# Decoder layer on one core: attention weights laid out by partition and turned by the host, norm columns in one load, last block's copies before sums

### Which function is being tuned?

```python
x = x + attn(layernorm(x))                   # x: 32 x 64 x 256
x = x + xattn(layernorm(x), ctx_512)
x = x + ffn(layernorm(x))                    # 8 experts, top 2

def attn(x, ...):                            # 16 heads of 16
    q = layernorm(x, ln_q_g, ln_q_b) @ Wq + bq
    kv = layernorm(x, ln_kv_g, ln_kv_b) @ Wkv + bkv
    # scale, rotate, layernorm of each head with ln_h_g, ln_h_b
    a = softmax(qn @ kn.T / sqrt(16)) @ v
    return a @ Wo + bo

def xattn(hidden_q, kv_c, ...):              # 16 heads: K 128, D_C 64, D_CQ 192, R 64
    q_big = rope(einsum('bshk,hkq->bshq', (hidden_q @ Wq.T), w_kc_q))
    kv_r = rope(kv_c)
    q_r = einsum('bshq,hqr->bhsr', q_big, W_qr)
    k_r = einsum('bld,hdr->bhlr', kv_r, W_kr)
    attn = softmax(einsum('bhsr,bhlr->bhsl', q_r, k_r))
    ctx_c = einsum('bhsl,bld->bhsd', attn, kv_r)
    ctx = einsum('bhsd,hkd->bhsk', ctx_c, w_kc_kv)   # then heads side by side
    return ctx @ Wo.T
```

### What was edited?

The host hands over Wq and Wkv joined and by partition, both Wo, w_kc_q, w_kc_kv and the cross-attention's Wq by partition, and its Wo, W_qr and W_kr turned. Each is read by one load with long rows, straight into the tile that the folds read. The turning products, their copies and their waits are gone. The four norm vectors and the two of the heads (sixteen loads of 64 bytes before) come as one 128 x 10 array, whose load is issued first on ScalarE's queue. In the last block of the cross-attention `context_out` stands before `cross_sum`.

```diff
...
-        lncol = s1("lncol", [P, 4, KD])
-        hcol = s1("hcol", [P, 2])
+        columns = s1("columns", [P, 4 * KD + 2])
+        lncol, hcol = columns[:, 0:4 * KD].rearrange("p (n k) -> p n k", k=KD), columns[:, 4 * KD:4 * KD + 2]
...
-        wqr_s = s2("wqr_s", [HQ, XH, 2, XC])
-        wkr_s = s2("wkr_s", [XC, XH, XC])
-        wo_s = Space(nc, s2.at)("wo_s", [P, 2, XH * XK])
         wqrT = s2("wqrT", [XC, 8, 4 * HQ])
         wkrT = s2("wkrT", [XC, XH, XC])
         wkv_s = s2("wkv_s", [P, XH, XC])
-        woT = s2("woT", [P, 2, 4, D])
+        woT = s2("woT", [P, XH, D])
...
             def scores(c, pair):
                 p2 = c % 2
                 w.wait_ge(s_keys, 2 * c + 2)
-                w.wait_ge(s_oT, 8)
                 w.wait_ge(s_wp, 4)
                 w.wait_ge(s_ex, 4 * c + 2 * pair)
                 for q in range(4):
...
                     last = mm(e, bank[7][:, 0:D], cvT[:, k, :], wo1[:, k, :], k == 0, k == KD - 1)
                 last.then_inc(s_bias, 1)
 
-            def keys_T(n):
-                w.wait_ge(d_keys, 48)
-                bank2_free("kT", n)
-                if n < 8:
-                    for h in range(4):
-                        last = e.transpose(bank[2][0:XC, h * HQ:(h + 1) * HQ], wqr_s[:, (n // 2) * 4 + h, n % 2, :], ident[0:HQ, 0:HQ])
-                else:
-                    for h in range(8):
-                        last = e.transpose(bank[2][0:XC, h * 64:(h + 1) * 64], wkr_s[:, 8 * (n - 8) + h, :], ident[0:XC, 0:XC])
-                last.then_inc(s_kTp, 1)
-
             def keys_fold(n):
 
-                w.wait_ge(s_kT, 10)
+                w.wait_ge(d_keys, 32)
                 bank2_free("wk", n)
                 for g8 in range(8):
                     cols = slice(XC * g8, XC * (g8 + 1))
...
                               wq_s[:, 2 * hp + g, k * P:(k + 1) * P], wkc_s[:, 2 * hp + g, :].rearrange("p (t q) -> p t q", t=2), True, True)
                 last.then_inc(s_fps, 1)
 
-            def outputs_T(n):
-                w.wait_ge(d_outs, 32)
-                w.wait_ge(s_oT, n)
-                transposes(e, [(bank[3][:, (h * 2 + t) * P:(h * 2 + t + 1) * P], wo_s[:, t, (2 * n + h) * P:(2 * n + h + 1) * P])
-                               for h in range(2) for t in range(2)]).then_inc(s_oTp, 1)
-
             def outputs_fold(g):
                 w.wait_ge(s_crow, 1)
-                w.wait_ge(s_oT, 2 * g + 2)
+                w.wait_ge(d_outs, 32)
                 w.wait_ge(s_wp, g)
                 for q in range(2):
                     for h2 in range(2):
                         h, at = 2 * q + h2, 64 * (h2 ^ (g > 1))
-                        last = mm(e, bank[4][at:at + 64, q * D:(q + 1) * D], wkv_s[:, 4 * g + h, :], woT[:, g % 2, h, :], True, True)
+                        last = mm(e, bank[4][at:at + 64, q * D:(q + 1) * D], wkv_s[:, 4 * g + h, :], woT[:, 4 * g + h, :], True, True)
                 last.then_inc(s_wpp, 1)
 
             def first_norm_T(c):
...
 
             def weights():
                 w.wait_ge(d_cst, 16)
-                w.wait_ge(d_ln, 64)
+                w.wait_ge(d_ln, 16)
                 for n in range(2):
                     for k in range(KD):
                         last = e.tensor_scalar(bwide[:, n, k, :], C("ones"), lncol[:, 2 * n + 1, k:k + 1], None, ALU.mult)
                 last.then_inc(s_bwide, 1)
                 e.tensor_copy(onesr[:, :], C("ones"))
-                w.wait_ge(d_w1, 32)
+                w.wait_ge(d_w1, 16)
                 done = 0
                 for k in range(KD):
                     for n, lo, hi in ((0, 0, D), (2, D, 3 * D)):
...
                         rope_products(blk + 1, s)
                     if s < 8:
                         cross_max(blk, s)
+                    if 4 <= s < 12 and blk == 3:
+                        context_out(blk, s - 4)
                     if 1 <= s < 9 and blk == 3:
                         cross_sum(blk, s - 1)
-                    if 4 <= s < 12:
+                    if 4 <= s < 12 and blk < 3:
                         context_out(blk, s - 4)
                     if s - 2 in OUT_AT:
                         cross_out(blk, OUT_AT[s - 2])
...
 
         def scalar(e):
             w = Waits(e)
+            e.dma_start(columns[:, :], a["norm_columns"]).then_inc(d_ln, 16)
             e.dma_start(cst[:, :], const_dram).then_inc(d_cst, 16)
-            for n, s in enumerate(["L0_attn_ln_q_g", "L0_attn_ln_q_b", "L0_attn_ln_kv_g", "L0_attn_ln_kv_b"]):
-                e.dma_start(lncol[:, n, :], a[s].rearrange("(k p) -> p k", p=P)).then_inc(d_ln, 16)
             for s, lo, hi in (("L0_attn_bq", 0, D), ("L0_attn_bkv", D, 3 * D), ("L0_attn_bo", 3 * D, 4 * D)):
                 e.dma_start(brow[:, lo:hi], a[s].rearrange("(o n) -> o n", o=1).broadcast_to([P, hi - lo])).then_inc(d_brow, 16)
 
...
             def values_bias():
                 w.wait_ge(s_bias, 2)
                 e.activation(cvT[:, :, :], bank[6][:, 0:2 * P].rearrange("p (k c) -> p k c", k=KD), ACT.Copy).then_inc(s_cvT, 1)
-
-            def keys_T(n):
-                w.wait_ge(s_kTp, n + 1)
-                if n < 8:
-                    e.activation(wqrT[:, n, :], bank[2][0:XC, 0:4 * HQ], ACT.Copy).then_inc(s_kT, 1)
-                else:
-                    e.activation(wkrT[:, 8 * (n - 8):8 * (n - 8) + 8, :], bank[2][0:XC, :].rearrange("p (h d) -> p h d", d=XC), ACT.Copy).then_inc(s_kT, 1)
 
             def keys_fold(n):
                 w.wait_ge(s_wkp, n + 1)
...
                 w.wait_ge(s_qk, 16)
                 e.activation(xth[:, :, half_cols(c)], two_halves(bank[0]), ACT.Copy).then_inc(s_xth, 1)
 
-            def outputs_T(n):
-                w.wait_ge(s_oTp, n + 1)
-                w.wait_ge(s_wpp, n // 2 - 1)
-                e.activation(woT[:, n // 2 % 2, 2 * (n % 2):2 * (n % 2) + 2, :], bank[3][:, :].rearrange("p (h n) -> p h n", h=2), ACT.Copy).then_inc(s_oT, 1)
-
             def outputs_fold(g):
                 w.wait_ge(s_wpp, g + 1)
                 e.activation(wop[:, 2 * g:2 * g + 2, :], bank[4][:, :].rearrange("p (q n) -> p q n", q=2), ACT.Copy).then_inc(s_wp, 1)
 
             for name, c in in_order(("xth", "qkb0", "qkb1", "sq", "vbd", "keys0", "keys1", "E0", "E1", "E2", "E3", "C0", "C1", "C2", "C3", "aT",
-                                     "cvT", "kTe", "wke", "oTe", "wpe", "qfh0", "qfh1", "fnh")):
+                                     "cvT", "wke", "wpe", "qfh0", "qfh1", "fnh")):
                 if name == "xth":
                     normed_high(c)
                 elif name in ("qkb0", "qkb1"):
...
             w = Waits(e)
             xv = a["x"].rearrange("b s d -> (b s) d").rearrange("(t p) d -> p t d", p=P)
             e.dma_start(x3[:, 0:2, :], xv[:, 0:2, :]).then_inc(d_x0, 16)
-            e.dma_start(w1[:, :, 0:D], a["L0_attn_Wq"].rearrange("(k p) n -> p k n", p=P)).then_inc(d_w1, 16)
-            e.dma_start(w1[:, :, D:3 * D], a["L0_attn_Wkv"].rearrange("(k p) n -> p k n", p=P)).then_inc(d_w1, 16)
+            e.dma_start(w1[:, :, :], a["L0_attn_Wqkv"]).then_inc(d_w1, 16)
             for t in (2, 9):
                 e.dma_start(x3[:, t:t + 7, :], xv[:, t:t + 7, :]).then_inc(d_x1, 16)
-            e.dma_start(wo_s[:, :, :], a["L0_xattn_Wo"].rearrange("(t o) n -> o t n", o=P)).then_inc(d_outs, 16)
-            e.dma_start(wkv_s[:, :, :], a["L0_xattn_w_kc_kv"].rearrange("h k d -> k h d")).then_inc(d_outs, 16)
-            e.dma_start(wo1[:, :, :], a["L0_attn_Wo"].rearrange("(k p) n -> p k n", p=P)).then_inc(d_wo1, 16)
-            for n, s in enumerate(["L0_attn_ln_h_g", "L0_attn_ln_h_b"]):
-                for r in range(8):
-                    e.dma_start(hcol[r * HD:(r + 1) * HD, n:n + 1], a[s].rearrange("(d o) -> d o", o=1)).then_inc(d_hcol, 16)
-            for t in range(2):
-                e.dma_start(wqr_s[:, :, t, :], a["L0_xattn_W_qr"][:, t * HQ:(t + 1) * HQ, :].rearrange("h q r -> q h r")).then_inc(d_keys, 16)
-            e.dma_start(wkr_s[:, :, :], a["L0_xattn_W_kr"].rearrange("h d r -> d h r")).then_inc(d_keys, 16)
-            e.dma_start(wq_s[:, :, :], a["L0_xattn_Wq"].rearrange("(h k) i -> k h i", k=XK)).then_inc(d_stage, 16)
-            e.dma_start(wkc_s[:, :, :], a["L0_xattn_w_kc_q"].rearrange("h k q -> k h q")).then_inc(d_stage, 16)
+            e.dma_start(woT[:, :, :], a["L0_xattn_Wo"]).then_inc(d_outs, 16)
+            e.dma_start(wkv_s[:, :, :], a["L0_xattn_w_kc_kv"]).then_inc(d_outs, 16)
+            e.dma_start(wo1[:, :, :], a["L0_attn_Wo"]).then_inc(d_wo1, 16)
+            e.dma_start(wqrT[:, :, :], a["L0_xattn_W_qr"].rearrange("r g t h q -> r (g t) (h q)")).then_inc(d_keys, 16)
+            e.dma_start(wkrT[:, :, :], a["L0_xattn_W_kr"]).then_inc(d_keys, 16)
+            e.dma_start(wq_s[:, :, :], a["L0_xattn_Wq"]).then_inc(d_stage, 16)
+            e.dma_start(wkc_s[:, :, :], a["L0_xattn_w_kc_q"]).then_inc(d_stage, 16)
 
             w.wait_ge(d_cst, 16)
```

(45 more changed lines are left out.)

### Where does the old version spend its time?

One profiled execution on the slowest core, in us unless ns is written; L12 is line 12 of the kernel. 1 busy time (PEld: TensorE's weight loads), 2 busy tenths in 40 slices (PEclk: granted clock), 3 DMA queues, 4 the chain that ended last, 5 costly groups with the idle time before them and its releaser, 6 DMA issues.

```text
span 657.6 us, 15052 instructions
## 1 busy us (share of the span) xinstructions
PE 594.6 (90%) x5596; PEld 451.8 (69%) x5596; DVE 494.1 (75%) x1169; ACT 338.0 (51%) x1179; POOL 254.2 (39%) x232
## 2 busy tenths in 40 slices
PE   2788989999899999999999999999997889999990
PEld 1456777778788676776777766777565568888880
DVE  3999899999567797747987389874796796755567
ACT  1368999989681015731257112670237754455551
POOL 2104000000003854832457834677344502554334
PEclk9999999989899999999999999999999999999996
DMA  8599991000000000000000120001117123343376
GB/s 279 171 317 355 325 327 50 2 2 1 2 1 17 17 1 3 1 7 11 1 3 1 65 65 1 2 2 66 49 61 245 49 58 84 103 137 121 104 254 220
DMA packets 40583, 58.96 MB, mean 90 GB/s; under 512 B 14944, under 2 KB 35040, under 8 KB 39872
## 3 DMA queue, kind: packets, MB, share of 16 engines
q1 hardware_dynamic: 34096, 45.94, 22.8%
q0 software_dynamic: 3408, 9.34, 3.9%
q10 hardware_dynamic: 3008, 2.72, 1.3%
HBM read 46.56 MB, written 29.40 MB: 116 GB/s over the span
## 4 chain that ended last, share of the span: by engine, by line
PE 69%; DVE 15%; ACT 9%; issue 4%; DMA 1%; another core or an unknown queue 1%; ACTq 0%; DVEq 0%
PE bank L401 59%; PE bank L410 9%; ACT ex L1690 2%; DVE x L1589 2%; ACT kbd L1680 2%; DMA lncol<-in_L_attn_ln_kv_b 1%; DVE wlo L1522 1%; DVE nmax L1097 1%; DVE m L1196 1%; ACT ex L1800 1%; DVE yr L1059 1%; DVE hvar L1064 1%; ACT xth L1646 1%; DVE newton L1078 1%
## 5 line engine op out<-in xcount | busy, mean ns | idle before, releaser
L1967 POOL TENSOR_TENSOR r<-m,m 128x512 f32<-128x512 f32 x80 | 104.4, 1328 | 102.2 <-DVE m L1196 87.6
L1196 DVE TENSOR_TENSOR m<-bank,cst 128x512 f32<-128x512 f32 x192 | 121.8, 684 | 24.5 <-PE bank L401 19.9
L1800 ACT ACTIVATE ex<-bank,nmax 128x64 f32<-128x64 f32 x256 | 73.0, 336 | 24.5 <-DVE nmax L1488 24.4
L401 PE MATMUL bank<-xth,wbh 128*128 128x512 f32 x192 | 79.9, 416 | 0.0
L401 PE MATMUL bank<-xth,wbl 128*128 128x512 f32 x192 | 75.2, 392 | 0.0
L401 PE MATMUL bank<-xtl,wbh 128*128 128x512 f32 x192 | 75.0, 391 | 0.0
L1783 ACT ACTIVATE qc<-bank 128x512 f32<-128x512 f32 x32 | 17.4, 595 | 102.1 <-PE bank L401 102.1
L401 PE MATMUL bank<-wop,qc 128*128 128x256 f32 x256 | 62.1, 388 | 0.2
L2014 POOL DMA_INDIRECT results<-ys,place x39 | 37.6, 964 | 52.0 <-ACT ys L1872 38.2
L401 PEld LDWEIGHTS bank<-wop,qc 128*128 128x128 f32 x256 | 46.4, 190 | 13.9 <-issue 7.5
L1690 ACT ACTIVATE ex<-bank,nmax 128x64 f32<-128x64 f32 x256 | 54.2, 355 | 2.5 <-DVE nmax L1097 2.4
(11 more groups left out here) (243 smaller groups left out, 1425.7 us busy)
## 6 DMA issues: line engine op xcount, KB each, us to landing
slots<-in_fill SPq DMA_DIRECT2D x1, 17544.0 KB, 64.5
xs<-slots SPq DMA_DIRECT2D x39, 129.0 KB
gb<-results SPq DMA_DIRECT2D x6, 512.0 KB, 6.8
wo_s<-in_L_xattn_Wo SPq DMA_DIRECT2D x1, 2048.0 KB, 18.5
wq_s<-in_L_xattn_Wq SPq DMA_DIRECT2D x1, 2048.0 KB, 12.1
wraw<-in_L_ffn_Wg SPq DMA_DIRECT2D x8, 256.0 KB, 3.8
wraw<-in_L_ffn_Wu SPq DMA_DIRECT2D x8, 256.0 KB, 4.0
wraw<-in_L_ffn_Wd SPq DMA_DIRECT2D x8, 256.0 KB, 5.6
```

What stands on the lines that cost most here:

```text
L401: return e.matmul(o, l, r, start=start, stop=stop, skip_group_check=True)
L1196: last = e.tensor_tensor(m4[n % 2][m][:, :].rearrange("p (b s) -> p b s", s=S), products[half][:, :].rearrange("p (b s) -> p b s", s=S), t ...
L1800: last = e.activation(ex[b % 4][:, h * 64:(h + 1) * 64], score_banks(b)[odd][:, n * 64:(n + 1) * 64], ACT.Exp, bias=nmax[b % 4][:, 4 * odd ...
L1967: last = e.tensor_tensor(rope[n % 6][half][:, :], m4[n % 2][first][:, :], m4[n % 2][second][:, :], op)
```

### How fast was the old version?

| | |
|---|---|
| median time | 657.81 us |
| profiled execution, its own time | 659.45 us |
| span of the profile | 657.6 us |
| mean granted clock of TensorE | 0.986 |
| TensorE busy | 594.6 us (90%) |
| VectorE busy | 494.1 us (75%) |
| ScalarE busy | 338.0 us (51%) |
| GpSimd busy | 254.2 us (39%) |
| Wkv of self-attention, issued at 1.73 us | 8.5 us to landing |

### What did the forecast say?

Three engines were taken to share the limit of the self-attention part, with TensorE saturated past 200 us. The sum was 657.8 - 2.9 - 1 - 3.5 - 0.3 = 650.1 us, forecast as 650 us, range 645.5 to 654.

### What happened to the run time?

About level: a run takes 0.47% less time than it did.

The changed kernel takes 655.68 us, the median of 20 runs from 650.99 to 658.22; the kernel before took 658.01 us beside it (656.04 to 659.91). The ratio is 0.9953, with a 95% interval of 0.994 to 0.9966: 0.3 to 0.6% faster, about a third of what was forecast, and outside the forecast range.

A forecast was written before the change was run, and what follows sets the result against it.

The forecast's parts named there:

- the removal of the turning products: Self-attention: without the products turning Wo, W_qr and W_kr, minus 1 and minus 3.5 us.
- The start: Kernel's start: norm columns in one load issued first, so their fold into w1 and all behind start earlier, minus 2.9 us.
- Turning Wo away: Self-attention, 34 to 46 us: VectorE works 11.45 of 12 us and hides Wo's turning; about minus 1 us with its neighbours.
- Turning W_qr and W_kr away: Self-attention, four periods between 66 and 168 us: about half of such idle time should close, minus 3.5 us.
- Past 200 us, all carried through: Past 200 us: TensorE is saturated with work that stays, so the whole earlier gain is carried through.
- The last block: Last block: contexts' copies release banks sooner but hold the sums back, minus 0.3 us.
- The clock, held as the way to the other side: Longer TensorE gaps halve its clock in several stretches; with loads no earlier, 660 us; any slower result had chance 0.03.

### Why was the prediction wrong?

The direction was right and the size was not: 650 us was forecast, with a range of 645.5 to 654, and 655.68 us was measured. The forecast was a sum of four gains, 2.9, 1, 3.5 and 0.3 us; 2.3 us came.

The step that failed is the removal of the turning products (the 1 and the 3.5): forecast to save 4.5 us, it cost about 2.2. On one chip, where the kernel before took 658.86 us, the full change took 656.67, and the kernel before with only the norm columns and w1 in one load each and the last block's new order, all turning products kept, took 654.43. The main cause is that the turning products had kept TensorE's clock up. With them gone TensorE idles 3.78 and 4.55 us in the first two chunks of self-attention, its granted clock falls to half behind each gap, and VectorE, which sets the pace there, waits longer for TensorE's results. Twelve and sixteen idle products put into those two gaps brought the changed kernel from 656.67 to 653.94 us. With the gaps filled the removal bought 0.5 us by the medians (653.94 against 654.43, six runs each), which isn't clear of noise.

That the direction came true is partly luck. With the last block's old order put back, the rest of the change took 659.78 us, level with the kernel before (ratio 1.0006, interval 0.999 to 1.0023). The gain came from the term that was forecast smallest.

- **The start, 2.9 us forecast.** The fold of the norm columns started 2.50 us earlier (10.32 us against 12.82). The mechanism was right and the size a little off: the columns came in time, but the constants behind them landed by 8.05 us and not by 5.77 and held up the first xhat by 0.6 us. Where the clock stayed full up to there, all of it lived on: the first maximum of scores came 2.77 us ahead with the turning products kept and 2.74 with the gaps filled.
- **Turning Wo away, 1 us forecast from VectorE's idle time between 34 and 46 us.** This failed. VectorE was nearly always busy, but at two points it waits for the high part of x, which ScalarE copies from TensorE's result. With turning these waits were 0.25 and 0.73 us; without it, at half clock, 0.71 and 1.71 us in one profiled execution and 0.71 and 3.09 us in another. The lead at the first maximum of scores shrank to 0.76 us; in the second execution that maximum came 0.63 us later than in the kernel before. Even at full clock the removal bought nothing here: the first maximum came at 47.61 us with the gaps filled and at 47.58 with the turning kept. The work taken off was oversized too: 8.7 and 7.9 us for Wo's and W_qr's products are sums of single durations, which overlap. Four of Wo's take 0.66 us together and not 1.09, and TensorE's busy time fell by 6.4 us in all (594.6 to 588.2).
- **Turning W_qr and W_kr away, 3.5 us forecast as half of VectorE's idle time.** This failed too. One chunk takes 17.76 us before and 17.78 after, measured between the same maxima of two chunks. The windows of one chunk, before and then after (stretch and its length, then busy us of TensorE, its weight loads, VectorE, ScalarE and GpSimd, the granted clock, DMA share and GB/s):

```profile
93.88:111.64 17.76, 16.62 (x206) 13.46 (x202) 16.64 (x39) 16.82 (x55) 1.28 (x1) 1.00 0.40 137
```

```profile
92.93:110.71 17.78, 15.92 (x202) 12.70 (x200) 16.65 (x40) 16.34 (x53) 1.28 (x1) 1.00 0.00 1
```

TensorE loses the 0.7 us of turning and ScalarE the 0.5 us of its copy, while VectorE's 16.64 us stay. Its only wait for another engine in that time is 0.7 us, for ScalarE's high part, in both; the rest is short gaps between its own instructions, which the forecast counted as idle time that other engines could give back. A loop that VectorE sets doesn't shorten when the others do less. Only where the clock is low does the pace change. The kernel before has two stretches below full clock of its own, at 138 to 146 us (0.90 and 0.67 in windows of 4 us) and at 174 to 182 (0.67 and 0.91). Between the maxima at 111.64 and 158.71 us, where it turns the last of W_qr and most of W_kr, it took 47.07 us. The changed kernel took 47.05 between the same two in the execution whose clock was also low around 142 to 146 us (0.57), and 46.51 in the one whose clock was full until 154 us. So with the clock low in the same place the turning there was worth nothing.
- **Past 200 us, all carried through.** This held. The lead over the kernel before at the last maximum of self-attention is found again at the last block's first maximum: 2.78 and 2.69 us in one execution of the changed kernel, 3.81 and 3.75 with the gaps filled, 2.97 and 3.00 with the turning kept. In the other execution of the changed kernel a lag is: 1.03 and 1.06 us.
- **The last block, 0.3 us forecast.** The mechanism was named and mis-sized by ten: with the sums put back first the changed kernel took 659.78 us and not 656.67, so the order is worth 3.1 us. TensorE writes the next context only once VectorE has copied the last (two such waits, of 1.86 and 1.29 us, show with the sums first, and one of 1.00 us with the copies first), and later scores stand behind that context in TensorE's order. Ahead of its maxima of scores VectorE waited 6.4 us in the last block with the sums first and 1.6 us with the copies first; for 3.6 us of the 6.4 the profile names no releaser. From the block's first maximum to the one behind the experts' table it took 24.18 us before and 20.54 after; about 0.5 us of it is given back in the expert weights' low parts behind.
- **The clock, held as the way to the other side.** That with longer gaps TensorE's clock falls to half was named as the strongest rival, priced at 660 us, with 3 chances in 100 for any slower kernel; the window quoted for it, 103 to 125 us, is one in which TensorE was busy. That the gaps would grow could have been read: the turning products of Wo stood ahead of a 2.02 us wait for xhat and filled the stretch before the heads' turning, so without them TensorE would wait longer there. The mechanism came true and its price did not, as the start and the last block outweighed it. The times of the 30 runs of the changed kernel on two occasions go with the clock: a median of 654.05 us for the nine whose mean granted clock is 0.98 or more, 656.70 us for the 21 below.

The Trainium skill, TensorE: Matmul & The Clock Gate, in What's actually happening, says that the throttled clock is the default and that activity releases it, by how busy TensorE has been. By that rule the products taken out were what held it up; the trace agrees, with 0.59 from 26 to 30 us without them and 1.00 with them or with fillers. The same section has the monitor run free of the kernel, so that runs of one kernel differ; here the two profiled executions of the same kernel agree with that, where VectorE's second wait is 1.71 us in one and 3.09 us in the other. Why most runs get the longer stretches isn't shown here, nor what lowers the clock later on: in the changed kernel it averages 0.80 and 0.77 from 154 to 162 us, where TensorE's longest wait since 125 us is 0.91 us.

### What carries over to other kernels?

Before taking work off TensorE because it is only preparation, look at what idle time it will leave, and behind it at who waits for the next product: 2.7 us of this kernel hung on two gaps of 4 us in a stage that VectorE paces. Idle time is worth something only if it is one wait for another engine; count the waits by releaser and not span less busy time. And in a pipeline where one engine, in order, both frees buffers and reduces, put what frees a buffer first: the swap of two calls was worth more than all the turned weights.

### What did the runs show of the hardware?

- Runs of one kernel on one core differ by some us: 20 runs of the changed kernel lie within 7.2 us (650.99 to 658.22), where the 20 of the kernel before beside it lie within 3.9. On the second occasion it was 5.6 us (10 runs) against 4.5 (21 runs), and 4.6 for six with the gaps filled.
- With the turning kept, TensorE waited 2.67 us for a load ahead of 23.84 us, and its clock stayed at 1.00 from 22 to 47 us; in the changed kernel it fell behind waits of 3.78 and 4.55 us.
- With a load of 10 columns ahead of one of 863.5 KB, and a joined w1 load on the other queue, the large one landed 2.3 us later. About 0.5 us of it is its later issue; it took 6.8 us from issue to landing and not 5.0. The first load of x, issued at 0.72 us in both, took 3.1 us and not 5.4. Which of the two edits did it wasn't tried.
- From 16 to 33 us the rate rose from 171 to 326 GB/s, but longer rows aren't what shows. In the kernel before SyncE issued the sixteen small loads of the head vectors one after another from 22.72 to 30.61 us, and the DMA engines were busy 3% of the time from 26 to 30. With these loads gone and most short rows kept (13472 packets under 512 bytes, 14944 before, 7312 after) the slice had 275 GB/s. The Trainium skill, DMA: Bandwidth & Descriptors, in Specifications, puts the least transfer for full rate at 512 bytes; no run here shows it, as from 16 to 18 us, with the engines busy all along, the rate was 397 GB/s before and 421 after. No load of weights was waited for in either kernel past 25 us.
